# A two-layer graph kernel on eight cores: other order of the work between layer 0 and layer 1, and normalisation by another engine

### What is the reference?

```python
# layer 0
q = einsum('bnd,ed->bne', x, Wq); k = ...Wk; v = ...Wv
rel = adj.T[None] * einsum('bnd,bmd->bnm', q, k)
rel = rel / norm(rel, axis=2, keepdims=True)
x = layernorm(x + einsum('bnm,bmd->bnd', rel, v))
# layer 1 (heads of 32)
q, k, v = x @ Wq + bq, x @ Wk + bk, x @ Wv + bv
scores = einsum('bqhd,bkhd->bhqk', q, k) / sqrt(32) + (1 - adj) * -1e9
out = einsum('bhqk,bkhd->bqhd', softmax(scores), v) @ Wo + bo
x = layernorm(x + out)
```

### Which lines change?

- TensorE transposes the first half of x1 behind all eight relation tiles of the second half, not behind six; the first output tile of the second half comes ahead of the first projections.
- ScalarE normalises x1 tiles 0 to 3 (before: GpSimd two, VectorE two) and 4 and 5 (before: VectorE) as `rstd*x + shift`; VectorE computes `shift` from mean and rstd. VectorE keeps tiles 6 and 7.
- GpSimd adds the output bias to x1 only when the second half is transposed.
- Projection (qk, 0, 3) now comes ahead of the first score. Behind scores 0 and 1 and the first transposed unit come (v1, 1, 1), (qk, 1, 2) and (qk, 1, 3); before it was (qk, 0, 3) and (qk, 1, 3) behind scores 0 and 1. The two late jobs are both in bank SUMS (before: SUMS and COLS).
- Of the second half of the K stacks, head 0's parts 0 and 2 are issued as soon as the high part of k is written, head 1's parts 0 and 2 from ScalarE's queue, and the rest from SP behind the low part.

```diff
@@ -55,7 +55,6 @@
 HALF_BANK = (COLS, 2)
 HALF_SUMS = (0, 1)
-TURN_AT = 6
 PARTS = 3
 NRING = 3
 ADJ = 2
@@ -63,6 +62,7 @@
 SQ = 4
 LAG = 2
 ADDS = T - 1
+OURS = 2
 POOL_TILES = {0: 2, 2: 4}
 OUR_TILES = {2: 2, 3: 3, 4: 4}
@@ -76,16 +76,16 @@
     jobs += [("rel", 0, m) for m in range(T)]
     jobs += [("G", 1, m) for m in range(C)]
     jobs += [("out", 0, t) for t in range(TH)]
-    jobs += [("rel", 1, m) for m in range(TURN_AT)]
+    jobs += [("rel", 1, m) for m in range(T)]
     jobs += [("x1T", 0, c) for c in range(C)]
-    jobs += [("rel", 1, m) for m in range(TURN_AT, T)]
+    jobs += [("out", 1, 0)]
     jobs += [("qk", 0, 0), ("qk", 0, 1)]
-    jobs += [("out", 1, t) for t in range(TH)]
+    jobs += [("out", 1, t) for t in range(1, TH)]
     jobs += [("qk", 0, 2), ("v1", 0, 0)]
     jobs += [("x1T", 1, c) for c in range(C)]
     jobs += [("v1", 0, 1)]
-    jobs += [("qk", 1, 0), ("qk", 1, 1), ("v1", 1, 0), ("v1", 1, 1)]
-    jobs += [("qk", 1, 2), ("qk", 0, 3), ("qk", 1, 3)]
+    jobs += [("qk", 1, 0), ("qk", 1, 1), ("qk", 0, 3), ("v1", 1, 0), ("v1", 1, 1)]
+    jobs += [("qk", 1, 2), ("qk", 1, 3)]
     return jobs
@@ -96,8 +96,8 @@
 INDEX = {name: i for i, name in enumerate(JOBS)}
-LATE = {("qk", 0, 3): SUMS, ("qk", 1, 3): COLS}
-FIRST_BANK = -(len(JOBS) - len(LATE)) % RING
+LATE = {("qk", 1, 2): SUMS, ("qk", 1, 3): SUMS}
+FIRST_BANK = (RING - 1 - (len(JOBS) - len(LATE))) % RING
 def bank(name):
@@ -243,6 +243,7 @@
         rnorm = sb("rnorm", [P, T])
         mv = sb("mv", [P, T, 2])
         rstd = sb("rstd", [P, T])
+        shift = sb("shift", [P, T])
         least = sb("least", [P, UNITS])
         rowsum = sb("rowsum", [P, UNITS])
         rrow = sb("rrow", [P, UPG])
@@ -312,6 +313,7 @@
         pool_step = sem("pool_step")
         rstd_ready = sem("rstd_ready")
+        shift_ready = sem("shift_ready")
         x1_ready = sem("x1_ready")
         x1b_ready = sem("x1b_ready")
         q_scaled = sem("q_scaled")
@@ -367,12 +369,11 @@
             eng.wait_ge(signal, value)
             eng.sem_inc(passed, 1)
-        def load_k(sp, hg, cols, inc):
-            for j in range(HPG):
-                for r in range(HPG if hg else PARTS):
-                    sp.dma_start((KS1 if hg else KS0)[r * HD:(r + 1) * HD, j, cols],
-                                 (k1 if hg else k0)[j * HD:(j + 1) * HD, r % 2, cols]).then_inc(ks_in[hg][j], inc)
+        def load_k(eng, hg, j, parts, cols, inc):
+            for r in parts:
+                eng.dma_start((KS1 if hg else KS0)[r * HD:(r + 1) * HD, j, cols],
+                              (k1 if hg else k0)[j * HD:(j + 1) * HD, r % 2, cols]).then_inc(ks_in[hg][j], inc)
         def load_q(sp, g):
@@ -421,15 +422,22 @@
             sp.wait_ge(drained, 1 + done(("qk", 0, 0)))
             sp.wait_ge(stacks_ready, 2)
-            load_k(sp, 0, first, 16)
+            for j in range(HPG):
+                load_k(sp, 0, j, range(PARTS), first, 16)
             sp.wait_ge(drained, 1 + done(("qk", 0, 1)))
             load_first_q(sp)
+            sp.wait_ge(high, cut_high(("qk", 1, 0)))
+            load_k(sp, 0, 0, (0, 2), second, 16)
             sp.wait_ge(drained, 1 + done(("qk", 1, 0)))
-            load_k(sp, 0, second, 16)
+            load_k(sp, 0, 0, (1,), second, 16)
+            load_k(sp, 0, 1, (1,), second, 16)
+            for j in range(2, HPG):
+                load_k(sp, 0, j, range(PARTS), second, 16)
             sp.wait_ge(drained, 1 + done(("qk", 1, 2)))
-            load_k(sp, 1, slice(0, N), 32)
+            for j in range(HPG):
+                load_k(sp, 1, j, range(HPG), slice(0, N), 32)
             for g in range(2, GROUPS):
@@ -489,20 +497,11 @@
                 for k, part in enumerate((tiles,) if h == 0 else (slice(TH, T - 1), slice(T - 1, T))):
                     inverse_deviation(pool, h + k, part).then_inc(rstd_ready, 1)
-                if h == 0:
-                    alone(pool, rstd_ready, 1)
-                    for t in range(2):
-                        pool.tensor_scalar(x1[:, t], x1[:, t], mv[:, t, 0:1], rstd[:, t:t + 1],
-                                           ALU.subtract, ALU.mult).then_inc(x1_ready, 1)
             pool.wait_ge(wo_in, 16 * 3)
-            for h in range(2):
-                for t in range(h * TH, (h + 1) * TH):
-                    if t == h * TH:
-                        pool.wait_ge(bank_filled, done(("x1T", h, C - 1)))
-                    pool.tensor_tensor(x1[:, t], x1[:, t], bob[:], ALU.add).then_inc(x1b_ready, 1)
+            pool.wait_ge(bank_filled, done(("x1T", 1, C - 1)))
+            for t in range(T):
+                pool.tensor_tensor(x1[:, t], x1[:, t], bob[:], ALU.add).then_inc(x1b_ready, 1)
             def deviation_out(n):
@@ -640,9 +639,9 @@
                     last = mm(PS[:, COLS, t:t + 1], sums[:, t * P:(t + 1) * P], ones[:], start=True, stop=True)
                 last.then_inc(cols_ready, 1)
-            def out_tiles(h):
-                for t in range(TH):
+            def out_tiles(h, tiles):
+                for t in tiles:
                     to = start_job(("out", h, t))
                     for m in range(T):
                         if t == 0:
@@ -697,22 +696,22 @@
             rel_tiles(0, range(T))
             project_g(1)
             wait_drained(("v0", T // 2 - 1))
-            out_tiles(0)
-            rel_tiles(1, range(TURN_AT))
+            out_tiles(0, range(TH))
+            rel_tiles(1, range(T))
             turn_x1(0)
-            rel_tiles(1, range(TURN_AT, T))
+            out_tiles(1, range(1))
             pe.wait_ge(w1_high, 3)
             pe.wait_ge(w1_low, 3)
             project_qk(0, (0, 1))
-            out_tiles(1)
+            out_tiles(1, range(1, TH))
             project_qk(0, (2,))
             values(0, (0,))
             turn_x1(1)
             values(0, (1,))
             project_qk(1, (0, 1))
-            values(1, (0, 1))
-            project_qk(1, (2,))
+            project_qk(0, (3,))
+            values(1, (0,))
             def score(u):
@@ -740,7 +739,7 @@
             def wait_copied(job):
                 if job is None:
-                    wait_drained(("qk", 1, 2))
+                    wait_drained(("v1", 1, 1))
                 elif job[0] != "b":
                     pe.wait_ge(pt_a if job[0] == "a" else rT_ready, 1 + job[1] + 1)
                 elif act_copies_second(job[1]):
@@ -753,8 +752,6 @@
                 pe.wait_ge(probs, u + 1)
                 for k, (half, turned) in enumerate((("a", turned_a), ("b", turned_b))):
                     wait_copied(turned_before((half, u)))
-                    if (half, u) == ("a", 1):
-                        wait_drained(("qk", 1, 3))
                     for i in range(TH):
                         t = k * TH + i
                         last = nc.tensor.transpose(PS[:, turn_bank((half, u)), i * P:(i + 1) * P],
@@ -839,17 +836,19 @@
             pe.wait_ge(stacks_ready, 2)
-            wait_drained(("qk", 1, 0))
+            wait_drained(("qk", 1, 1))
             score(0)
-            project_qk(0, (3,))
+            values(1, (1,))
             wait_drained(("v1", 1, 0))
             score(1)
-            project_qk(1, (3,))
-            wait_drained(("qk", 1, 2))
+            project_qk(1, (2,))
             score(2)
             for u in range(UNITS):
                 g, r = divmod(u, UPG)
                 turn(u)
+                if u == 0:
+                    wait_drained(("qk", 1, 2))
+                    project_qk(1, (3,))
                 if g == LAST - 1 and r == 1 or g == LAST and r == 2:
                     project_out(g - LAST + 1)
@@ -955,15 +954,29 @@
             for m in range(C):
                 high_half(G[:, 0, m, :], ("G", 1, m))
             negate_mask(0)
-            rel_high(1, range(TURN_AT))
+            def normalise(t):
+                act.wait_ge(shift_ready, 1 + t // TH)
+                act.activation(x1[:, t], x1[:, t], ACT.Identity, bias=shift[:, t:t + 1],
+                               scale=rstd[:, t:t + 1]).then_inc(x1_ready, 1)
+            rel_high(1, (0, 1))
+            for t in range(TH):
+                normalise(t)
+                rel_high(1, (2 + t,))
+            rel_high(1, (T - 2, T - 1))
             high_x1T(0)
-            rel_high(1, range(TURN_AT, T))
-            high_qk(0, (0,))
-            high_qk(0, (1,))
+            high_qk(0, (0, 1))
             negate_mask(1)
+            for t in range(TH, TH + OURS):
+                normalise(t)
             high_qk(0, (2,))
             high_x1T(1)
-            high_qk(1, (0, 1, 2))
+            high_qk(1, (0,))
+            act.wait_ge(high, cut_high(("qk", 1, 0)))
+            load_k(act, 0, 1, (0, 2), slice(HALF, N), 16)
+            high_qk(1, (1,))
+            high_qk(0, (3,))
             def exps(u):
@@ -983,9 +996,8 @@
                 act.wait_ge(o_ready, 1 + LAST)
```

(42 more changed lines are left out.)

### What did one profiled run look like?

One profiled execution on the slowest core, in us unless ns is written; L12 is line 12 of the kernel. 1 busy time (PEld: TensorE's weight loads), 2 busy tenths in 40 slices (PEclk: granted clock), 3 DMA queues, 4 the chain that ended last, 5 costly groups with the idle time before them and its releaser, 6 DMA issues.

```text
span 234.0 us, 4728 instructions; the slowest of 8 cores (230.0 to 234.0 us)
## 1 busy us (share of the span) xinstructions
PE 217.7 (93%) x1774; PEld 170.2 (73%) x1774; DVE 176.2 (75%) x322; ACT 157.7 (67%) x277; POOL 71.8 (31%) x91
## 2 busy tenths in 40 slices
PE   2699999999799999799999999999999999999991
PEld 1499889986599898566676767676767667667680
DVE  0457893359824666999989899889898888986854
ACT  2536778036680132999998998989989969977610
POOL 8100483048810660006022031031220310470362
PEclk9999999999999999999999999999999999999997
DMA  5999950000024404781011010010110100010012
GB/s 122 279 275 316 326 119 3 3 0 0 0 59 100 103 16 109 181 202 48 22 35 37 0 48 22 10 51 14 34 35 3 51 20 0 0 41 9 0 48 90
DMA packets 14501, 16.55 MB, mean 71 GB/s; under 512 B 2960, under 2 KB 11152, under 8 KB 14480
## 3 DMA queue, kind: packets, MB, share of 16 engines
q1 hardware_dynamic: 14480, 16.26, 25.4%
HBM read 8.39 MB, written 1.05 MB: 40 GB/s over the span
## 4 chain that ended last, share of the span: by engine, by line
PE 83%; DVE 8%; DMA 3%; ACT 2%; issue 1%; SPq 1%; POOL 0%; POOLq 0%; DVEq 0%
PE PS L581 26%; PE PS L760 25%; PE PS L774 12%; PE PS L729 11%; PE PS L679 3%; DMA xTin<-in_xT 3%; PE PS L601 2%; DVE nr L1171 2%; PE PS L794 2%; DVE PS L1080 1%; ACT nr L971 1%; DVE rel L1074 1%; DVE pt L1256 1%; SPq L398 1%; PE PS L640 1%
## 5 line engine op out<-in xcount | busy, mean ns | idle before, releaser
L1171 DVE CUSTOM_DVE_ANT_0 nr<-PS,negmask 128x1024 f32<-128x1024 f32 x64 | 77.7, 1217 | 2.4 <-issue 1.0
L971 ACT ACTIVATE nr<-nr,least 128x1024 f32<-128x1024 f32 x64 | 73.5, 1149 | 3.3 <-DVE least L1171 2.4
L760 PEld LDWEIGHTS PS<-ident,nr 128*128 128x128 f32 x512 | 56.2, 141 | 21.7 <-issue 14.7
L760 PE MATMUL PS<-ident,nr 128*128 128x128 f32 x512 | 69.2, 278 | 2.2 <-DVE qlo L1129 1.4
L1256 DVE COPY pt<-PS 128x512 f32<-128x512 f32 x56 | 38.6, 689 | 9.9 <-PE PS L760 9.5
L1003 ACT ACTIVATE pt<-PS 128x512 f32<-128x512 f32 x64 | 38.0, 594 | 11.2 <-PE PS L760 11.2
L729 PE MATMUL PS<-KS,QS 128*128 128x512 f32 x128 | 45.1, 433 | 0.0
L515 POOL TENSOR_TENSOR rrow<-rowsum,minus 128x8 f32<-128x8 f32 (+1 forms) x8 | 12.5, 1562 | 78.3 <-ACT nr L971 78.3
L774 PE MATMUL PS<-pt,vs 128*32 128x256 f32 x448 | 30.2, 385 | 0.0
L581 PE MATMUL PS<-v0h,rel 128*128 128x256 f32 x128 | 23.8, 284 | 0.0
L581 PE MATMUL PS<-G,xT 128*128 128x512 f32 x96 | 22.5, 391 | 0.1
(11 more groups left out here) (101 smaller groups left out, 260.4 us busy)
## 6 DMA issues: line engine op xcount, KB each, us to landing
negmask<-in_adj SPq DMA_DIRECT2D x4, 1024.0 KB, 13.5
KS<-k SPq DMA_DIRECT2D x16, 128.0 KB
KS<-k SPq DMA_DIRECT2D x24, 64.0 KB, 2.0
QS<-QO SPq DMA_DIRECT2D x48, 32.0 KB, 1.9
xTin<-in_xT SPq DMA_DIRECT2D x4, 256.0 KB, 6.5
xs<-in_x SPq DMA_DIRECT2D x1, 1024.0 KB, 15.5
QS<-qlo SPq DMA_DIRECT2D x24, 32.0 KB, 1.9
out<-x SPq DMA_DIRECT2D x3, 256.0 KB, 2.2
```

The source lines that it names most:

```text
L760: last = nc.tensor.transpose(PS[:, turn_bank((half, u)), i * P:(i + 1) * P], nr[:, u % NRING, t * P:(t + 1) * P], ident[:])
L971: act.activation(nr[:, u % NRING], nr[:, u % NRING], ACT.Exp, bias=least[:, u:u + 1], scale=-1.0, accum_out=rowsum[:, u:u + 1]).then_inc(p ...
L1171: v.tensor_tensor_reduce(out=nr[:, u % NRING], in0=PS[:, k:k + 2].rearrange("p k n -> p (k n)"), in1=negmask[:, q0 // P + qi], scale=1.0, ...
```

### How fast was the old version?

| | before |
|---|---|
| time, median of 3 (lowest to highest) | 236.43 us (236.14 to 237.03) |
| the profiled execution: its own time | 236.16 us |
| its span (the slowest core, core 3) | 234.0 us (cores: 230.0 to 234.0) |
| busy: PE / DVE / ACT / POOL | 93% / 75% / 67% / 31% |
| mean granted TensorE clock, cores | 0.993 to 0.999 |
| chain that ended last, by engine | PE 83%, DVE 8%, DMA 3%, ACT 2% |

### What was predicted before the run?

TensorE bounds the long part (104 to 227 us), so an earlier score pipeline counts: first mask 4.2 us earlier less 1.4 us is 2.8 us; 236.4 - 2.8 = 233.6 us, range 232.6 to 235.2.

### Faster or slower?

Run time went down by 1.1%.

| | before | after |
|---|---|---|
| time, median of 4 runs each (lowest to highest) | 236.28 us (235.81 to 237.03) | 233.60 us (233.59 to 233.87) |
| ratio of the times | | 0.9887 (95% interval 0.9868 to 0.9907) |
| the profiled execution: its own time; its span | 236.16; 234.0 us | 233.59; 231.2 us |
| busy PE / DVE / ACT / POOL | 93 / 75 / 67 / 31% | 94 / 75 / 69 / 30% |

The kernel became 1.1% faster (2.7 us in the medians). Each core reaches the second half's relation tiles at its own moment (43.7 to 47.7 us in the profiled execution before, 44.4 to 46.8 us after), and the change does nothing ahead of them. So the two traces are best compared from that point, the start of the first relation tile of the second half, on each core by itself. From there the end came 186.2 to 186.4 us later before, and 183.7 to 184.8 us later after (median 183.9): 2.4 us less.

What follows compares the result with a forecast made beforehand.

Steps and rivals of the forecast that it cites:

- The gaps ahead of the first score: Ahead of the first score: TensorE's three waits of 0.34, 1.22 and 0.45 us all close, worth 2.0 us.
- One projection fewer ahead of the first score: Between the second transposes' users and first score: four projection-sized jobs instead of five; one takes 1.40 us.
- What is given back: From the first mask on: VectorE's extra job costs 0.7 us, VectorE and ScalarE behind later-finished projections another 0.7 us.
- lead of 4.2 us at the first mask: First mask at 87.8 us instead of 92.01: first score near 87.0 us, and a projection's cut now behind it.
- The gap of 1.44 us at the second unit's transposes: TensorE's wait for the late q cut at 97.58 us goes, but lay beside VectorE's work; not added.
- The K stacks as a way to lose: ScalarE's two K issues and later loads hold back scores 0 to 3; end 237.5 us; over 0.5% slower: 0.03.

### Why was the prediction right in the time, and where it was not?

**What made the kernel faster is the first part: TensorE no longer waits while x1 is normalised, cut and turned.** With the new order, ScalarE's normalisation and the later bias alone, and the rest as before, the kernel took 233.45 us against 236.19 us, ratio 0.9873 (0.9845 to 0.9901). That is as fast as the whole change (233.60 against 236.28 us, ratio 0.9887, 0.9868 to 0.9907). The late projections and split K loads (the second part) alone took 236.48 us against 236.19 us, ratio 1.0007 (0.9985 to 1.0029). The forecast of 233.6 us was met, but partly by luck: the gaps gave about 1.0 us more than it had, and against that stood 0.7 us more given back and about 0.5 us of waiting for K.

**The gaps ahead of the first score: right, but too small.** Three idle times of TensorE (0.34, 1.22 and 0.45 us) were to give 2.0 us. With the first part alone 2.96 us were gained on core 3, by starts: the eight relation tiles with the first transposes took 11.71 instead of 13.22 us, the two first projections 2.85 instead of 4.35 us, from the third projection to the second transposes it was 3.03 instead of 3.40 us, and the four output tiles with the norm columns took 0.42 us more. All of it arrived at the end: 186.3 us from the first relation tile to the end before, 183.4 us with this part.

Two things were wrong in this term. First, it left out a fourth gap that the change closes too: TensorE waited 0.27 us ahead of the first projection, by its row for ScalarE's high part of a relation tile (60.92 us below). Second, it took a row's idle time for the price of a wait. A matmul of 512 columns starts 0.23 us after the one before it but its own row lasts 0.39 us (its end is modelled in this profile), so the end that idle time is counted from lies 0.16 us behind the moment when the next could have started. A short wait leaves no mark on TensorE at all. One hid behind the first transposes: the row of the seventh relation tile showed no idle time, though its weight load waited for VectorE's cut, and it began 1.19 us after the transposes where 0.79 us are enough with the first part. In sum 2.28 us of listed idle time in four gaps were worth 3.38 us, less the 0.42 us more in the output tiles. The gap ahead of the second transposes alone gave less than its row lists (0.37 of 0.45 us): with the first part they still begin 0.35 us after the job before, where 0.12 us is usual, and no idle time is listed. The timeline of the kernel before, all engines:

```profile
50.98 2.44 POOL L496 TENSOR_SCALAR x<-x,mv,rstd 128x256 f32<-128x256 f32 x2 [0.23 <-POOL rstd L452]
...
53.29 1.53 DVE L1118 TENSOR_SCALAR x<-x,mv,rstd 128x256 f32<-128x256 f32 x1
...
53.38 1.29 POOL L477 TENSOR_TENSOR QO<-sq 128x512 f32<-128x512 f32 x1
...
55.94 0.40 DVE L1118 TENSOR_SCALAR x<-x,mv,rstd 128x256 f32<-128x256 f32 x1
...
57.59 0.53 PEld L581 LDWEIGHTS PS<-G,xT 128*128 128x128 f32 x3 [0.34 <-DVE rel L1074]
...
60.92 1.16 PE L679 MATMUL PS<-A,w 128*128 128x512 f32 x4 [0.27 <-ACT rel L929]
...
80.14 1.47 POOL L505 TENSOR_TENSOR x<-x,bob 128x256 f32<-128x256 f32 x2
...
80.20 0.81 DVE L1118 TENSOR_SCALAR x<-x,mv,rstd 128x256 f32<-128x256 f32 x1
```

VectorE was late there because one normalisation took 1.53 us where the next, the same operation on the same shape, took 0.40 us. When it began, GpSimd was still in an operation of its own (until 53.42 us), and GpSimd's next one ran until 54.67 us. The last normalisation, which the second transposes wait for (the third gap, 0.45 us), took 0.81 us: GpSimd had begun to add the output bias 0.06 us ahead of it. Both times are the same within 0.02 us on all eight cores. With the first part none of VectorE's normalisations took over 0.42 us on any core, and ScalarE's took 0.59 to 0.65 us. The Trainium skill says in SBUF — State Buffer, "Who interferes with whom", that VectorE in a two-port mode, which this operation can enter, and GpSimd exclude each other for a whole instruction, and that ScalarE never waits. By that rule the 1.53 and the 0.81 us fit, and so does a gain from giving the work to ScalarE and from adding the bias later. No run took engine, bias and order apart, so how much of the 2.96 us belongs to each stays open.

**One projection fewer ahead of the first score: right in size, worth nothing.** It was to bring the first score 1.4 us forward, and can: 38.3 us after the first relation tile where the K stack is no hindrance, against 39.8 us with the first part alone. The first mask came 2.1 us earlier by it (39.2 instead of 41.3 us), as a cut no longer stands ahead of it.

**What is given back: this is the step that failed most.** The prediction took 1.4 us off its lead of 4.2 us at the first mask, 0.7 us for one more job of VectorE and 0.7 us (for which it had no row) for standing behind late projections, and so kept 0.8 us of what the second part brings there. In truth the whole lead of the second part is gone by exponential 4 (counted from 0): 49.9 us after the first relation tile with it and without it, where no core waits for K. From there to the end every kernel took 133.5 us, so nothing of it is left. By starts, the 2.1 us went into 0.7 us of VectorE's own work that now follows the first mask and 0.8 us of waiting for each of the two late projections' high parts, less the 0.2 us that it waited without them. So the job was priced right, and the waits cost 1.4 us, not 0.7.

Behind the waits stands TensorE, in two ways. A projection moved from one side of the first score to the other still stands ahead of the fourth score. And between the first unit's transposes and the last projection TensorE itself waits about 0.5 us (0.23 us in its row) for VectorE's cut of the projection before, as both now share a bank; so the fourth score comes 45.3 us after the first relation tile, with the first part alone 44.8 us. Putting ScalarE's and VectorE's parts of the last projection behind the third exponential and the fourth mask brought the third exponential 1.15 us forward and the fifth only 0.12 us: VectorE then waited 0.6 us for TensorE's fourth score in place of the projection. These two causes are read from the traces; no run moved the projections further back, and none gave them a bank each.

**The gap of 1.44 us at the second unit's transposes, which I didn't add: right.** With the first part alone it remained (1.43 us), at a time as good as the whole change's, and VectorE had no idle time from the first mask until after it.

**The K stacks as a way to lose: the mechanism is real, its size smaller.** The prediction gave it as a way to 237.5 us, with no sum that leads there, and put it at nothing in its own forecast. With the new order the low part of k came 2.9 to 3.0 us earlier, not 2.3. The first score waited for the stack on all cores by 0.1 to 1.4 us (38.5 to 39.7 us against 38.3 us with only one part per head loaded), and the end followed (183.7 to 184.8 against 183.4 us). Heads 1 to 3 showed no such wait in TensorE's timeline. With the second part alone no core waited. With the whole change but the K loads as before the first score came at 39.2 us on every core; the time, 234.68 us, ratio 0.9925 (0.9893 to 0.9957), can't be told from the whole change by its interval, and the end came 0.5 us later than on the whole change's median core. The Trainium skill says in DMA: Bandwidth & Descriptors, "Issuing engines are not separate DMA queues", that a second issuing engine saves only the time of the sequencer. The trace agrees: the two issues on ScalarE took its queue 1.2 to 1.9 us and landed after 2.1 to 3.0 us, no sooner than the usual 2.0 us of SP's.

So the sum should have read: 2.9 us from the first part, nothing from the second, less about 0.5 us of waiting for K on the median core: 2.4 us from the first relation tile to the end, and 2.7 us in the medians of the times, where the slowest core of each execution also starts its second half at a different moment.

### What carries over to other kernels?

Measure a gap from start to start against the same work without one, not by its idle time, and look at the weight loads too. When one operation takes far longer than its like, look at what the other engines run beside it. Look for the point from which all variants run alike (here exponential 4, 133.5 us ahead of the end), and count a change by what it moves there: an earlier first score was worth nothing, because TensorE had the same work to do ahead of the fourth, and waited in it besides. And before an issue is moved to a second queue, compare when the data is needed with its landing time, not with the length of the queue.

### What did the hardware show that I had not expected?

- VectorE's normalisation of a 128x256 tile took 1535 ns at most beside 407 ns in the median, in one kernel, with GpSimd working on SBUF beside it; 407 to 412 ns after the change. The two slow ones (1535 and 815 ns on core 3) ended 0.15 us after GpSimd's operation did, on all eight cores.
- A DMA issue on SP took 1.88 us on one core of eight, against 0.6 us otherwise, and the transfer landed after 3.7 us, not 2.0. The first score was 1.4 us later for it on that core. ScalarE's queue began its own issues 0.01 us later, but that is not enough to explain it: with the late projections and split loads alone both queues began together on all eight cores, and SP's issue took 0.56 us; with one part per head and nothing on ScalarE's queue it took up to 1.34 us. On another core of the whole change two issues for the q stacks took 1.07 and 1.81 us before any of ScalarE's, and that core's first score was 1.2 us later. What delayed them wasn't isolated.
